# A graph layer, a linear-attention mixer and a routed feed-forward block on one core: the order of TensorE's work inside a step

## The chip, the cores and the metric

The kernel runs on one core of one Trainium2 chip. The metric is the device time of one execution in microseconds (us), as the median of several runs. The profile shows five engines: PE (TensorE, matrix products), DVE (VectorE), ACT (ScalarE), POOL (GpSimd) and SP (SyncE, which issues DMAs here). "PEld" is TensorE's weight load, which overlaps its products.

## What is computed

The input is 6250 nodes of 256 numbers and 200,000 edges, sorted by destination. The reference, cut to what matters:

```python
xn = layernorm(x)
# graph part: self-loops, symmetric norm dinv[src]*dinv[dst], then bias and ReLU
g = relu(segment_sum((xn @ W)[src] * norm, dst) + b)
# mixer: linear attention over all nodes, 8 heads, then a two-layer MLP
q, k = elu(q) + 1, elu(k) + 1
kv, ksum = k.T @ v, sum(k)                 # per head, over all nodes
t  = (q @ kv) / (q @ ksum + eps)
x1 = layernorm(t + xn);  m = layernorm(W2 @ gelu(W1 @ x1 + b1) + b2 + x1)
x  = x + g + m
# routed feed-forward: the best of 8 experts per node, limited capacity
x  = x + expert_ffn(layernorm(x))
```

## The kernel before

The nodes lie in 49 blocks of 128. `prepare` (the first 150 us) loads and normalises them, makes the table of transformed rows and sorts out which edges belong where. Then one long loop of **steps** does the graph part and the mixer together; routing and the experts follow it.

The graph part is done in two ways at once. For one half of the edge chunks the kernel makes small dense matrices: DVE compares codes with a ramp and so writes one-hot matrices (`one_hots`, tiles one_src and one_edge), TensorE multiplies them (`build`, tile p_b, L1401), ACT copies the counts to SBUF (`fill`, tile adj, L1827). Sixteen steps fill one group of 64 columns of `adj`; in the next sixteen steps TensorE multiplies that group with the node rows of all 49 blocks (`dense`, tile p_m, L1411: 49 products, none in the first two steps of a group, three or four in each of the other fourteen). There are 38 groups. ACT and DVE then move the sum out (`move`, tile rows_v, L2076), and TensorE brings it to its nodes (`combine`, L1423, in step 5 of a group). `turn_codes` (L1432) transposes the edge codes of a coming group. For the other half of the chunks POOL gathers table rows by indirect DMA into a ring of four buffers (L1324), DVE and ACT write a selection matrix (unit_sel, L2113 and L2000), and TensorE sums with it (`unit`, tile p_nd, L1564 and L1566). There are 220 such units, one in about 2.7 steps.

The **mixing products** are cut into 780 half-steps spread over 602 of the loop's steps, so a step has one or two, many of them without a product. A first pass over the blocks (`kv_half`, the first 120 steps) makes keys and values: transposes L1484, the product L1490, the running sum L1495, which needs DVE's keys (L2263). A second pass (`mix_half`) does the rest, for three blocks at a time in different phases: transposes L1440, attention L1456, transposes L1462, queries L1447, the two layers of the MLP L1470 and L1478. Each of them needs what ACT or DVE made of an earlier one: L1462 and L1447 share a PSUM tile with copies that ACT makes (L1784, L1756), L1478 needs ACT's gelu (L1763), L1440 needs DVE to be done with the queries (L2158).

The order on every engine is written out by hand: each engine has its own function `step(s)`, and queues are served in order. TensorE's runs, in one step, the mixing products, the dense products (and `combine` or `turn_codes` where due), the unit's products, and the build. The last product of the build counts up the semaphore `built`. It is by this semaphore alone that ACT and DVE learn that a mixing product is done: they wait until the build of that step is through (`steps_by`). `fill` and `one_hots` wait for it too, so the work of ACT and DVE for a step begins when the build of the step before ends.

Of the kernel before, what the change touches and what calls it, by code (L numbers as in the profile page):

```python
# [32 lines left out]
NV = 2 * NGD  # L33
# [59 lines left out]
def wait(eng, sem, value):  # L93

    if isinstance(value, int) and value <= 0:
        return
    eng.wait_ge(sem, value)
# [824 lines left out]
def edges_to_output(nc, sb, ps, sem, g):  # L922
# [34 lines left out]
    with ExitStack() as st:  # L957
# [103 lines left out]
        MOVE_AT, SEL_AT, COMBINE_AT, ADD_AT, TURN_AT, COPY_AT, CODE_AT = 0, 2, 5, 7, 9, 11, 13  # L1061
# [50 lines left out]
        def step_of(q):  # L1112

            return q * MIX_STEPS // NHALF

        def halves_at(step):

            return [q for q in range(step * NHALF // MIX_STEPS, min((step + 2) * NHALF // MIX_STEPS + 1, NHALF))
                    if step_of(q) == step]
# [9 lines left out]
        def units_at(step):  # L1129

            return [i for i in range(NGI) if unit_step(i) == step]
# [19 lines left out]
        def dense_range(j):  # L1151

            n = SPV - DENSE_AT
            return range(max(j - DENSE_AT, 0) * NBLK // n, max(j - DENSE_AT + 1, 0) * NBLK // n)
# [236 lines left out]
        def _(t_):  # L1391
# [3 lines left out]
            def build(n):  # L1395

                t_.wait_ge(one_src_ok, n + 1)
                t_.wait_ge(one_edge_ok, n + 1)
                wait(t_, filled, n - 1)
                for u in range(IB):  # L1400
                    mm = pe.matmul(p_b[n % 2][:, u * HI2:(u + 1) * HI2], one_src[:, n % ONER, :, u],  # L1401
                                   one_edge[:, n % ONER, :, u], start=True, stop=True)
                mm.then_inc(built, 1)

            def dense(k, j):

                for h in dense_range(j):
                    if h == 0:
                        t_.wait_ge(filled, (k + 1) * SPV)
                        wait(t_, moved, k)  # L1410
                    mm = pe.matmul(p_m[:], adj[:, k % 2, h, :], node16[:, h, :], start=(h == 0), stop=(h == NBLK - 1))  # L1411
                    if h == NBLK - 1:
                        mm.then_inc(dense_ok, 1)

            def combine(k):

                t_.wait_ge(moved, k + 1)
                t_.wait_ge(sel_ok, 2 * k + 2)
                if k > 0:
                    t_.wait_ge(summed, dense_sum[k - 1])  # L1420
                t_.wait_ge(codes_ok, min(k // 2 + 2, NGD))
                for a in range(2):
                    mm = pe.matmul(p_s[:, a * C:(a + 1) * C], sel[:, a, :], rows_v[:], start=True, stop=True)  # L1423
                mm.then_inc(combined, 1)

            def turn_codes(q):

                t_.wait_ge(coded, 2 * q + 2)
                if q > 1:
                    t_.wait_ge(summed, dense_sum[2 * q - 3])  # L1430
                for a in range(2):
                    mm = pe.transpose(p_s[:, a * P:(a + 1) * P], code_e[:, a, :], ident[:])  # L1432
                mm.then_inc(turned_codes, 1)
# [64 lines left out]
            def kv_half(it, k):  # L1498

                b, part = it * KVB + k // KSTEP, k % KSTEP  # L1500
                if part == 0 and b < NBLK:
                    kv_transposes(b)
                if part == 2:
                    if 0 < b <= NBLK:
                        kv_sums(b - 1, (b - 1) % 2, LAST if b == NBLK else P, b == 1, b == NBLK)
                    if b < NBLK:
                        kv_products(b)

            def mix_half(it, k):

                b = it - first_mix
                if k == X_AT and b < NBLK:
                    transposes_x(b)
                if k == A_AT and 0 <= b - 1 < NBLK:
                    attention(b - 1)
                if k == T_AT and 0 <= b - 2 < NBLK:
                    transposes_x1(b - 2)
                if k == Q_AT and b < NBLK:
                    queries(b)
                if k == H_AT and 0 <= b - 2 < NBLK:  # L1520
                    hidden(b - 2)
                if k == Y_AT and 0 <= b - 2 < NBLK:
                    output(b - 2)

            def step(s):

                T, j = divmod(s, SPV)
                for q in halves_at(s):
                    it, k = divmod(q, PER)
                    if it < NKV:  # L1530
                        kv_half(it, k)
                    else:
                        mix_half(it, k)
                if 1 <= T <= NV:
                    dense(T - 1, j)
                if 2 <= T and j == COMBINE_AT:
                    combine(T - 2)
                if T % 2 == 1 and T + 1 < NV and j == TURN_AT:
                    turn_codes((T + 1) // 2)
                for i in units_at(s):  # L1540
                    unit(i)
                if T < NV:
                    build(s)
# [11 lines left out]
            def unit(i):  # L1555

                if i == 0:
                    t_.wait_ge(line_out, 4)
                else:
                    t_.wait_ge(summed, unit_sum[i - 1])  # L1560
                t_.wait_ge(unit_scaled, i + 1)
                t_.wait_ge(landed[i % RING], 16 * GU * (i // RING + 1))
                for c in range(GU):
                    pe.matmul(p_g[:, 0:C], unit_sel[:, i % 2, 1, :, c], ring[:, i % RING, c, 0:C], start=(c == 0),  # L1564
                              stop=False)
                    mm = pe.matmul(p_g[:, 0:C], unit_sel[:, i % 2, 0, :, c], ring[:, i % RING, c, C:2 * C],  # L1566
                                   start=False, stop=(c == GU - 1))
                mm.then_inc(unit_ps, 1)
# [123 lines left out]
            for n in range(LASTSTEP):  # L1692
                step(n)
# [1015 lines left out]
```

## Time and profile before

| | |
|---|---|
| median of 3 runs | 2050.16 us (2050.07 to 2054.27) |
| the profiled execution | 2055.57 us, of which the span of the core's instructions is 2053.9 us |
| PE busy | 1754.7 us, 85% of the span |
| DVE, POOL, ACT busy | 73%, 54%, 51% of the span |
| keys and values, steps 0 to 119 | about 150 to 484 us |
| mixing pass, steps 120 to 607 | about 484 to 1523 us |
| what follows the loop's builds | about 1523 to 2054 us |

A busy share says how long an engine had something in it. What a change of order can move is idle time, so for each stretch the waits of an engine are read: who waited for whom, how long in total, how often, and the longest. In the listing in order of time, the bracket behind a row gives the idle time ahead of it and what ended it.

### The profile page before, as it was taken

The numbers are of one execution on the slowest core, as the hardware profiler recorded it, in microseconds if no ns is written. First come the engines' busy times: TensorE is split into PE (matmuls) and PEld (weight loads), VectorE is DVE, ScalarE is ACT, GpSimd is POOL, SyncE is SP. The second block draws the span as 40 slices with busy tenths as digits, with TensorE's granted clock in tenths as the row PEclk, the third lists the DMA queues.
The fourth block names the chain that finished last, engine by engine and source line by source line (L and its number), as shares of the span: only waits on it lengthen the run. The fifth ranks groups of instructions, "written<-read, shape, count | busy, mean of one in ns | idle before, by whom it ended". The sixth has DMA issues, their size and how long they took to land.

```text
span 2053.9 us, 35839 instructions
## 1 busy us (share of the span) xinstructions
PE 1754.7 (85%) x11331; PEld 1356.0 (66%) x11331; DVE 1497.2 (73%) x4795; ACT 1052.1 (51%) x2321; POOL 1113.8 (54%) x1125
## 2 busy tenths in 40 slices
PE   7718888889888888988888988888997769999997
PEld 6615555556666666666666666666666659998997
DVE  7864444446788788788888787888756857887886
ACT  2415445444555555555555555555433555565553
POOL 7315454446766667666676766676660033343441
PEclk9859999999999999999999999999995579999998
DMA  7243233233333333333333333333347442222320
GB/s 240 67 134 93 85 90 86 85 90 91 106 106 100 109 104 108 98 106 97 107 107 105 103 104 105 101 111 99 93 115 262 114 117 74 72 86 74 93 64 8
DMA packets 130920, 211.13 MB, mean 103 GB/s; under 512 B 31971, under 2 KB 95294, under 8 KB 130612
## 3 DMA queue, kind: packets, MB, share of 16 engines
q0 software_dynamic: 51408, 135.50, 23.3%
q1 hardware_dynamic: 64836, 62.89, 9.6%
q10 hardware_dynamic: 14496, 10.53, 1.6%
q8 instruction: 90, 1.47, 0.3%
q14 instruction: 90, 0.74, 0.1%
HBM read 177.83 MB, written 35.47 MB: 104 GB/s over the span
## 4 chain that ended last, share of the span: by engine, by line
PE 65%; DVE 13%; issue 7%; ACT 6%; DMA 2%; POOL 1%; DVEq 1%; ACTq 0%; SPq 0%; POOLq 0%
PE p_m L1411 14%; PE p_b L1401 8%; PE p_nd L1564 4%; PE p_y L1685 4%; PE p_q L1490 4%; PE p_nd L1566 4%; PE p_s L1685 4%; PE p_b L1671 3%; PE p_y L1478 2%; PE p_t L1447 2%; PE p_q L1596 2%; PE p_nd L1671 2%; PE p_m L1671 2%; PE p_y L1470 2%; PE p_y L1495 2%
## 5 line engine op out<-in xcount | busy, mean ns | idle before, releaser
L1324 POOL DMA_INDIRECT ring<-node_table,unit_src x880 | 884.7, 1005 | 488.7 <-PE p_nd L1566 244.9
L1827 ACT CAST adj<-p_b 128x392 f16<-128x392 f32 x608 | 294.1, 484 | 527.4 <-PE p_b L1401 517.3
L1411 PE MATMUL p_m<-node_halves,adj 128*128 128x512 f16 x1862 | 501.7, 387 | 2.2 <-DVE rows_v L2076 2.1
L2049 DVE TENSOR_TENSOR one_src<-iota,codes 128x512 bf16<-128x512 bf16 x608 | 254.5, 419 | 309.3 <-PE p_b L1401 305.0
L1401 PE MATMUL p_b<-one_edge,one_src 128*128 128x98 bf16 x2432 | 315.6, 266 | 1.7 <-DVE one_src L2049 1.0
L1401 PEld LDWEIGHTS p_b<-one_edge,one_src 128*128 128x128 bf16 x2432 | 239.0, 116 | 82.2 <-issue 12.5
L1411 PEld LDWEIGHTS p_m<-node_halves,adj 128*128 128x128 f16 x1862 | 185.5, 103 | 129.3 <-issue 24.9
L1564 PE MATMUL p_nd<-ring,unit_sel 128*128 128x256 f16 x880 | 210.0, 278 | 50.1 <-issue 37.5
L2049 DVE TENSOR_TENSOR one_edge<-iota,codes 128x392 bf16<-128x392 bf16 x608 | 216.5, 356 | 0.0
L1566 PE MATMUL p_nd<-ring,unit_sel 128*128 128x256 f16 x880 | 209.9, 278 | 0.0
L1378 POOL DMA_INDIRECT out_dram<-oo,slot_node x64 | 75.4, 1178 | 221.4 <-DVE oo L2537 209.4
L1564 PEld LDWEIGHTS p_nd<-ring,unit_sel 128*128 128x128 f16 x880 | 100.7, 114 | 93.3 <-issue 61.4
L1360 POOL DMA_INDIRECT rows<-node_features,slot_row x64 | 72.6, 1135 | 140.3 <-DVE slot_node L2658 121.2
L2000 ACT ACTIVATE unit_sel<-unit_sel 128x512 f16<-128x512 f16 x220 | 139.0, 632 | 14.5 <-DVE unit_sel L2113 14.0
L1566 PEld LDWEIGHTS p_nd<-ring,unit_sel 128*128 128x128 f16 x880 | 101.0, 115 | 16.1 <-issue 1.0
L2125 DVE TENSOR_TENSOR acc<-acc,p_nd 128x256 f32 x220 | 91.5, 416 | 17.3 <-PE p_nd L1566 6.8
L1490 PE MATMUL p_q<-wq_sb,xnT_m 128*128 128x512 f32 x196 | 96.5, 616 | 0.5 <-ACT xnT_m L1727 0.5
L2113 DVE TENSOR_TENSOR unit_sel<-iota,unit_code 128x512 f16<-128x512 bf16 x220 | 92.3, 420 | 0.0
L1447 PE MATMUL p_t<-xnT_m,wq_sb 128*128 128x128 f32 x392 | 54.8, 283 | 31.0 <-ACT x1T L1756 30.5
L1478 PE MATMUL p_y<-w2t_sb,gT 128*128 128x256 f32 x196 | 63.0, 451 | 19.1 <-ACT gT L1763 19.1
L1685 PE MATMUL p_s<-w2h,hTh 128*128 128x256 f32 x256 | 75.6, 295 | 3.0 <-DVE hTl L2545 3.0
L2545 DVE TENSOR_TENSOR hTl<-hbuf,hTh 128x978 fp32r<-128x978 f32 x64 | 75.4, 1179 | 2.2
(385 smaller groups left out, 3831.5 us busy)
## 6 DMA issues: line engine op xcount, KB each, us to landing
ring<-node_table,unit_src POOLq DMA_INDIRECT x880
xin<-in_x SPq DMA_DIRECT2D x98, 128.0 KB, 2.4
w1raw<-in_w SPq DMA_DIRECT2D x8, 1024.0 KB, 5.5
w2raw<-in_w SPq DMA_DIRECT2D x8, 1024.0 KB, 6.5
res<-in_x SPq DMA_DIRECT2D x7, 896.0 KB, 11.0
mixed_rows<-rows_out_m SPq DMA_DIRECT2D x49, 128.0 KB
res<-mixed_rows SPq DMA_DIRECT2D x7, 896.0 KB, 11.3
node_features<-res ACTq DMA_DIRECT2D x20, 256.0 KB, 2.7
```

The source lines that it names most:

```text
L1324: nc.gpsimd.indirect_dma_start(ring[:, i % RING, c, :], None, table, bass.IndirectOffsetOnAxis(unit_src[:, i, c:c + 1], 0)).then_inc(lande ...
L1401: mm = pe.matmul(p_b[n % 2][:, u * HI2:(u + 1) * HI2], one_src[:, n % ONER, :, u], one_edge[:, n % ONER, :, u], start=True, stop=True)
L1411: mm = pe.matmul(p_m[:], adj[:, k % 2, h, :], node16[:, h, :], start=(h == 0), stop=(h == NBLK - 1))
L1478: pe.matmul(p_y[:, 0:C], gT[:, a, :], w2t_sb[:, a, :], start=(a == 0), stop=(a == CH - 1))
L1490: pe.matmul(p_kv, xnT[:, a, :], wq_sb[:, a, C:3 * C], start=(a == 0), stop=(a == CH - 1))
L1564: pe.matmul(p_g[:, 0:C], unit_sel[:, i % 2, 1, :, c], ring[:, i % RING, c, 0:C], start=(c == 0), stop=False)
L1566: mm = pe.matmul(p_g[:, 0:C], unit_sel[:, i % 2, 0, :, c], ring[:, i % RING, c, C:2 * C], start=False, stop=(c == GU - 1))
L1671: mm = pe.matmul(e_f[c % 4][:, 0:NH[h]], w[:, a, j * P:(j + 1) * P], b[:, a, h * NH[0]:h * NH[0] + NH[h]], start=(q == 0), stop=(q == len( ...
L1685: mm = pe.matmul(e_y[t % 2][:, 0:C], h[:, j, t * P:(t + 1) * P], w[:, j, :], start=(q == 0), stop=(q == len(parts) - 1))
L1827: nc.scalar.copy(adj[:, n // SPV % 2, :, n % SPV * 2 * IB:(n % SPV + 1) * 2 * IB] .rearrange("p h (u r) -> p h u r", r=2), p_b[n % 2][:, 0 ...
L2000: nc.scalar.activation(unit_sel[:, i % 2, 1], unit_sel[:, i % 2, 0], ACT.Copy, scale=float(1 << UNIT_EXP)).then_inc(unit_scaled, 1)
L2049: V.tensor_tensor(tile[:, n % ONER], iota4[:, 0:m, :], codes[:, q % 2, a, at:at + IB].rearrange("p (m u) -> p m u", m=1) .broadcast_to([P, ...
```

## The change

In TensorE's `step`, the loop over the half-steps moves from the front to behind `dense`, `combine` and `turn_codes`. A step then runs the dense products, the mixing products, the unit's products and the build. Nothing is added or taken away; the queues of DVE, ACT, POOL and SP stay as they are.

```diff
             def step(s):
                 T, j = divmod(s, SPV)
+                if 1 <= T <= NV:
+                    dense(T - 1, j)
+                if 2 <= T and j == COMBINE_AT:
+                    combine(T - 2)
+                if T % 2 == 1 and T + 1 < NV and j == TURN_AT:
+                    turn_codes((T + 1) // 2)
                 for q in halves_at(s):
                     it, k = divmod(q, PER)
                     if it < NKV:
                         kv_half(it, k)
                     else:
                         mix_half(it, k)
-                if 1 <= T <= NV:
-                    dense(T - 1, j)
-                if 2 <= T and j == COMBINE_AT:
-                    combine(T - 2)
-                if T % 2 == 1 and T + 1 < NV and j == TURN_AT:
-                    turn_codes((T + 1) // 2)
                 for i in units_at(s):
                     unit(i)
                 if T < NV:
                     build(s)
```

TensorE's queue in the mixing pass, group 23, steps 14 and 15; p_m is the dense sum, p_t and p_y are mixing tiles, p_b is the build. Before:

```order
L1401 MATMUL p_b<-one_edge,one_src 128x98 x3
L1447 MATMUL p_t<-xnT_m,wq_sb 128x128 [waits m_x1T,m_xnT]
L1447 MATMUL p_t<-xnT_m,wq_sb 128x128 x3
L1411 MATMUL p_m<-node_halves,adj 128x512 x3
L1401 MATMUL p_b<-one_edge,one_src 128x98 [waits filled,one_edge_ok,one_src_ok]
L1401 MATMUL p_b<-one_edge,one_src 128x98 x3
L1470 MATMUL p_y<-x1T,w1t_sb 128x128 [waits m_ysum,m_gelu,m_x1T]
L1470 MATMUL p_y<-x1T,w1t_sb 128x128 x3
L1411 MATMUL p_m<-node_halves,adj 128x512 x4
```

The same two steps of the changed kernel:

```order
L1401 MATMUL p_b<-one_edge,one_src 128x98 x3
L1411 MATMUL p_m<-node_halves,adj 128x512 x3
L1447 MATMUL p_t<-xnT_m,wq_sb 128x128 [waits m_x1T,m_xnT]
L1447 MATMUL p_t<-xnT_m,wq_sb 128x128 x3
L1401 MATMUL p_b<-one_edge,one_src 128x98 [waits filled,one_edge_ok,one_src_ok]
L1401 MATMUL p_b<-one_edge,one_src 128x98 x3
L1411 MATMUL p_m<-node_halves,adj 128x512 x4
L1470 MATMUL p_y<-x1T,w1t_sb 128x128 [waits m_ysum,m_gelu,m_x1T]
L1470 MATMUL p_y<-x1T,w1t_sb 128x128 x3
```

The three or four dense products, which wait for nothing there, now stand between a build and the mixing product that waits for ACT. The same place in the pass over keys and values (group 2, step 13), before:

```order
L1401 MATMUL p_b<-one_edge,one_src 128x98 x3
L1495 MATMUL p_y<-v,kf 128x130 [waits k_k]
L1495 MATMUL p_y<-v,kf 128x130
L1490 MATMUL p_q<-wq_sb,xnT_m 128x512 [waits k_k,k_xnT]
L1490 MATMUL p_q<-wq_sb,xnT_m 128x512
L1411 MATMUL p_m<-node_halves,adj 128x512 x4
```

and in the changed kernel:

```order
L1401 MATMUL p_b<-one_edge,one_src 128x98 x3
L1411 MATMUL p_m<-node_halves,adj 128x512 x4
L1495 MATMUL p_y<-v,kf 128x130 [waits k_k]
L1495 MATMUL p_y<-v,kf 128x130
L1490 MATMUL p_q<-wq_sb,xnT_m 128x512 [waits k_k,k_xnT]
L1490 MATMUL p_q<-wq_sb,xnT_m 128x512
```

Here the dense products moved ahead of the sum that waits for DVE's keys (k_k).

## Rows read from the trace of the kernel before

**Rows 1.** The page: busy time of each engine over the span.

```profile
PE 1754.7 (85%) x11331; PEld 1356.0 (66%) x11331; DVE 1497.2 (73%) x4795; ACT 1052.1 (51%) x2321; POOL 1113.8 (54%) x1125
```

**Rows 2.** The page: the chain that ended last, by engine.

```profile
PE 65%; DVE 13%; issue 7%; ACT 6%; DMA 2%; POOL 1%; DVEq 1%; ACTq 0%; SPq 0%; POOLq 0%
```

**Rows 3.** Stretches: length, busy PE, PEld, DVE, ACT, POOL, PEclk, DMA share, GB/s.

```profile
150.00:484.00 334.00, 289.12 (x1645) 185.68 (x1644) 148.04 (x446) 159.95 (x418) 168.87 (x173) 0.98 0.30 87
484.00:1523.00 1039.00, 913.37 (x6377) 679.85 (x6376) 847.52 (x3007) 574.85 (x1246) 726.38 (x719) 0.97 0.36 104
```

**Rows 4.** PE's waits, 484 to 1523 us: us in total, times, longest.

```profile
PE p_nd L1564 <- issue: 33.6, 32, 2.6
PE p_t L1447 <- ACT x1T L1756: 30.5, 31, 1.4
PE p_t L1462 <- ACT xnT_m L1784: 19.9, 25, 1.8
PE p_y L1478 <- ACT gT L1763: 19.1, 16, 3.1
PE p_t L1440 <- DVE kf L2158: 8.8, 13, 2.0
PE p_nd L1564 <- DVE acc L2125: 6.6, 7, 1.9
PE p_nd L1564 <- DVE acc L2104: 2.3, 2, 1.8
PE p_m L1411 <- DVE rows_v L2076: 1.7, 2, 1.1
```

**Rows 5.** The same wait of PE, 150 to 484 us, then 150 to 192 us.

```profile
PE p_y L1495 <- DVE kf L2263: 40.2, 36, 3.1
...
PE p_y L1495 <- DVE kf L2263: 8.0, 7, 2.5
```

**Rows 6.** PE in order of time, steps 14 and 15 of group 23.

```profile
1044.49 0.52 PE L1401 MATMUL p_b<-one_edge,one_src 128*128 128x98 bf16 x4
1046.38 1.13 PE L1447 MATMUL p_t<-xnT_m,wq_sb 128*128 128x128 f32 x8 [1.38 <-ACT x1T L1756]
1047.35 0.81 PE L1411 MATMUL p_m<-node_halves,adj 128*128 128x512 f16 x3
1048.00 0.52 PE L1401 MATMUL p_b<-one_edge,one_src 128*128 128x98 bf16 x4
1048.34 1.09 PE L1470 MATMUL p_y<-x1T,w1t_sb 128*128 128x128 f32 x8
```

**Rows 7.** ACT in order of time, the same place.

```profile
1045.05 0.48 ACT L1827 CAST adj<-p_b 128x392 f16<-128x392 f32 x1 [1.78 <-PE p_b L1401]
1045.43 0.81 ACT L1756 ACTIVATE x1T<-p_t,col_ln1b,col_ln1g 128x128 f32<-128x128 f32 x2
```

**Rows 8.** PE in order of time, step 5 of group 23.

```profile
1025.97 1.03 PE L1411 MATMUL p_m<-node_halves,adj 128*128 128x512 f16 x4
1026.83 1.03 PE L1423 MATMUL p_s<-rows_v,sel 128*128 128x256 f32 x4
```

**Rows 9.** The page's groups: all dense products.

```profile
L1411 PE MATMUL p_m<-node_halves,adj 128*128 128x512 f16 x1862 | 501.7, 387 | 2.2 <-DVE rows_v L2076 2.1
```

**Rows 10.** Waits of DVE, ACT and POOL, 484 to 1523 us.

```profile
DVE one_src L2049 <- PE p_b L1401: 132.0, 132, 5.1
...
ACT unit_sel L2000 <- DVE unit_sel L2113: 9.3, 15, 1.6
...
POOL ring L1324 <- PE p_nd L1566: 123.8, 99, 4.6
```

**Rows 11.** ACT and PE in order of time around a unit that waits.

```profile
806.09 1.28 ACT L1793 ACT_TABLE_LOAD   x1
...
807.71 0.61 ACT L2000 ACTIVATE unit_sel<-unit_sel 128x512 f16<-128x512 f16 x1
...
808.42 0.38 PE L1564 MATMUL p_nd<-ring,unit_sel 128*128 128x256 f16 x1 [2.56 <-issue]
```

**Rows 12.** A short stretch behind it, columns as in rows 3.

```profile
808.00:811.40 3.40, 2.98 (x15) 2.32 (x16) 0.79 (x4) 1.93 (x5) 0.84 (x1) 0.51 0.13 39
```

## The prediction, on record before the changed kernel ran

> **What bounds the kernel now.** I read the profile from the whole to the step. The busy times [rows 1] and the chain that ended last [rows 2] name TensorE: 85% busy, and 65% of the chain. So the time is TensorE's work plus its idle time, and only idle time can move here, since the change keeps every product. The stretches [rows 3] show where it idles: from 150 to 484 us 334.0 - 289.1 = 45 us, from 484 to 1523 us 1039.0 - 913.4 = 126 us. The second stretch also shows that DVE is not far behind: 847.5 of 1039 us busy, and its wait for the build, which is its real slack, is 132.0 us [rows 10]. The lists of waits then name who ends TensorE's idle time. In the mixing pass four waits belong to mixing products: L1447 30.5 us, L1462 19.9, L1478 19.1, L1440 8.8 [rows 4]. In the pass over keys and values it is one, L1495, 40.2 us [rows 5]. The rest is the unit's wait, 33.6 + 6.6 + 2.3 us [rows 4].
>
> What such a wait is shows in order of time. The build of one step starts at 1044.49 and its unwaited follower would start 0.34 us later, as 1048.00 to 1048.34 shows [rows 6]. But the queries need x1T. ACT begins its step when that build ends, copies the counts at 1045.05 and then makes x1T from 1045.43, 0.81 us long [rows 7], and TensorE starts at 1046.38 after 1.38 us idle [rows 6]. Behind the blocked product stand three dense products that need nothing from ACT; they run from 1047.35 to 1048.00, 0.65 us [rows 6]. This is a round trip TensorE to ACT to TensorE, timed from the end of the build, and the queue has independent work behind it.
>
> **What the change moves, and what it costs.** No instruction is added or removed. Between a build and a mixing product now stand the step's dense products. The wait of a mixing product is counted from the build before, which does not move against it, so each wait should shrink by the length of the dense products, down to zero. Those who wait for a mixing product lose nothing by its later place, because ACT and DVE wait for the build at the end of the same step, and that ends no later.
>
> *The cover.* Three dense products take 0.65 us [rows 6], four take 1026.83 - 1025.97 = 0.86 [rows 8], so about 0.216 each. There are 1862 of them [rows 9], 49 in each group of 16 steps, none in two of them: on average 49 x 0.216 / 16 = 0.66 us a step. I take waits to fall on steps with and without them alike. Combine and turn_codes move ahead too and add some cover in one step of sixteen or fewer; I leave that out.
>
> *Ceiling for each line* (times x 0.66, no more than the total):
> - L1447: 31 x 0.66 = 20.5 of 30.5 us
> - L1462: 25 x 0.66 = 16.5 of 19.9 us
> - L1478: 16 x 0.66 = 10.6 of 19.1 us
> - L1440: 13 x 0.66 = 8.6 of 8.8 us
> - L1495: the first group has no dense products, which leaves the 7 waits and 8.0 us before 192 us as they are [rows 5]; 29 x 0.66 = 19.1 of 32.2 us
>
> Together 75.3 us. A wait shorter than its cover does not use all of it. The means of L1462 and L1440 (0.80 and 0.68 us) lie so near to the cover that many must be shorter, those of L1478 and L1495 (1.2 and 1.1) far above. I take 0.85 of the ceiling, 64 us; the ends for this factor are 0.65 and 1.
>
> *What the idle time leaves out.* From the start at 1044.49 the wait cost 1046.38 - 1044.49 - 0.34 = 1.55 us, the trace counts 1.38 [rows 6]: the end of the last build product runs out behind it, 0.17 us. There are 31 + 25 + 16 + 13 + 29 = 114 such waits; where the cover suffices this goes too, and I take half of them: 57 x 0.17 = 10 us, between 0 and 19. Gross 74 us.
>
> *What is given back.* First, DVE. Its free time in the mixing pass is 132.0 of 1039 us [rows 10, 3], 12.7%. Of the 74 us about 55 lie there (56.2 x 0.85 = 48 plus 7), which would leave (132 - 55) / (1039 - 55) = 7.8%. Waits behind a fuller queue grow about as that share falls, 1.6 times. The waits in which TensorE or ACT stand behind DVE today are 8.8 + 6.6 + 2.3 + 1.7 [rows 4] and 9.3 [rows 10], some 29 us; 0.6 of that is 17 us. Ends: nothing, and all 48 us (DVE keeps its present free time).
> Second, the first dense product of a group waits for DVE's rows_v. It now comes before that step's mixing product, which used to fill that time. It waited twice, 1.7 us [rows 4]; with 38 groups and often no mixing product in that step I take 3 us, between 0 and 38 x 1.0 = 38.
> Third, the unit. Its wait, for a selection matrix that ACT delivers late behind a table load of 1.28 us [rows 11], counts from the build as well, and the work ahead of it in the step is the same sum in another order. It neither gains nor loses; where a mixing wait in the same step used to cover it I take 2 us.
> POOL, off the path, has 123.8 us in which it waits for TensorE [rows 10], more than anything taken from that pass, so the gathers follow.
>
> *Sum.* 74 - 17 - 3 - 2 = 52 us. The profiled execution took 2055.6 us and would take about 2004. The median of the runs is 5.4 us lower, and I carry the saving over unchanged: 2050.2 - 52 = 1998 us. By stretch: keys and values 334 - (16 + 2.5) = 315 us, mixing pass 1039 - 55 + 22 = 1006 us.
>
> **The rivals.**
>
> *DVE becomes the bound.* For it: 132 us is all its slack, spread over steps of unlike length, so it may lag in the long ones long before the mean is used up. Against it: TensorE waited directly for a build's operands so rarely that they stand in no larger row [rows 4]. If two thirds of the mixing pass's gain return, 18.5 + 55/3 - 5 = 32 us stay at most; I put it at 25 us, 2025 us, its span 8 to 35 us of gain.
>
> *Fewer stretches at half clock: a larger gain.* Behind the unit's wait of 2.56 us [rows 11] the granted clock is 0.51 for some 3.4 us [rows 12], the lower of the two levels (1.2 of 2.4 GHz). The mean is 0.97 and 0.98 in the two stretches [rows 3], so 0.03 x 1039 + 0.02 x 334 = 38 us of TensorE's pace are lost that way. If two thirds of that went with the waits, the gain would be 52 + 25 = 77 us, 1973 us. Against it: the fall shown stands behind a unit's wait, which stays, while the mixing product's wait of 1.38 us had its three dense products run at 0.65 us behind it [rows 6]. The Trainium skill, "TensorE: Matmul & The Clock Gate", Part 1 on the clock gate, says that throttled is the default and that recent activity of the engine releases it. By that rule a TensorE with 60 us less idle time should fall less often, and the time would be the 1973 us above; the trace agrees for the long wait and does not for the common short one.
>
> *The same time.* The hidden waits could come back one for one at the next thing TensorE waits for, the unit: its rows are the largest single wait of the mixing pass, 33.6 us [rows 4]. That needs ACT to be the true pace. It is busy 575 of 1039 us [rows 3], which speaks against it. 2050 us.
>
> *Slower.* One mechanism: the first dense product of each group, in its third step, now blocks the mixing product of that step when rows_v is late. If DVE ran so far behind that this happened in all 38 groups, the cost is about a mixing product's length (1.0 us, as 1046.38 to 1047.35 [rows 6]) each, 38 us. It decides the sign once the gain elsewhere is below 38 us, so it needs the DVE rival at its worst as well: 2050 - 25 + 38 = 2063 us. Two waits in 38 today [rows 4] speak against it.
>
> **How the numbers follow.** Forecast (gain of 35 to 75 us, 1975 to 2015): 0.62. DVE bound: 0.22. Larger gain: 0.07. The same: 0.05. Slower: 0.04. The first three are all faster by more than 0.2% (4 us, about what a measurement of this kernel can tell from no change): 0.91, within 0.2% 0.05, slower 0.04. The range holds the forecast, most of the DVE case and half of the larger gain: 1972 to 2032 us.
>
> **What would show it.** Right: in the mixing pass L1462 and L1440 nearly gone from TensorE's waits, L1447 near 12 us, L1478 near 10, L1495 near 24; the unit's waits about as they are; DVE's wait for the build near 95 us. Wrong in the cover: those rows hardly smaller. Wrong in what is given back: they shrink as said, but waits on DVE (acc, rows_v, one_src, kf) or the unit's grow by as much, and DVE's wait for the build falls far below 80 us. The clock: a granted clock above 0.98 in the mixing pass with rows at half clock gone.

## The result, and the profile after

The changed kernel takes 1983.25 us (median of 4 runs, 1979.22 to 1985.68); the kernel before took 2050.44 us beside it. The ratio is 0.9656, with a 95% interval of 0.9639 to 0.9673. That is 67 us faster by the medians and 71 us by the ratio, where 52 us were forecast (1998 us, with 1972 to 2032 as the range).

The page of the changed kernel, busy time over the span, which is now 1983.2 us [rows 1]:

```profile
span 1983.2 us, 35839 instructions
...
PE 1736.1 (88%) x11331; PEld 1359.2 (69%) x11331; DVE 1492.5 (75%) x4795; ACT 1052.7 (53%) x2321; POOL 1120.0 (56%) x1125
```

The same instructions ran; TensorE is busy 88% in place of 85%. Now the two passes, between the same three marks in both traces (the first build, the build of step 120, the last build). In the kernel before they lie at 149.8, 482.0 and 1522.6 us, so the passes took 332 and 1041 us. Its mixing pass between these marks, then both passes of the changed kernel, columns as in rows 3:

```profile
482.00:1522.60 1040.60, 914.97 (x6389) 681.07 (x6388) 849.47 (x3016) 575.83 (x1249) 727.58 (x721) 0.97 0.36 104
```

```profile
146.60:459.70 313.10, 284.05 (x1631) 186.02 (x1630) 146.09 (x438) 158.87 (x414) 167.13 (x170) 0.98 0.32 92
459.70:1447.60 987.90, 897.98 (x6390) 681.93 (x6389) 845.22 (x3016) 575.82 (x1249) 731.03 (x722) 0.98 0.38 109
```

The pass over keys and values lost 19 us (forecast 18.5), the mixing pass 53 us (forecast 33). What lies before the first build (147 for 150 us) and behind the last (536 for 531 us) moved by 3 to 4 us; over the profiles of the eleven experiments below these two stretches scatter from 145 to 150.5 and from 532 to 537 us, so I ascribe nothing there to the change.

TensorE's waits in the mixing pass of the changed kernel, to be held against rows 4, and then the one of the pass over keys and values, against rows 5 (us in total, times, longest):

```profile
PE p_nd L1564 <- issue: 38.9, 41, 2.3
PE p_t L1447 <- ACT x1T L1756: 11.2, 19, 1.3
PE p_y L1478 <- ACT gT L1763: 9.2, 10, 2.0
PE p_nd L1564 <- DVE acc L2125: 9.0, 8, 2.4
PE p_t L1462 <- ACT xnT_m L1784: 6.4, 12, 1.0
PE p_t L1440 <- DVE kf L2158: 4.5, 4, 2.0
PE p_m L1411 <- DVE rows_v L2076: 3.9, 4, 1.5
PE p_nd L1564 <- DVE acc L2104: 2.4, 2, 1.8
...
PE p_y L1495 <- DVE kf L2263: 24.2, 21, 2.7
```

The four waits of mixing products fell from 78.3 to 31.3 us, L1495 from 40.2 to 24.2. The unit's waits rose from 42.5 to 50.3, that of the first dense product from 1.7 to 3.9. The waits of the others in the mixing pass, against rows 10:

```profile
DVE one_src L2049 <- PE p_b L1401: 84.9, 92, 3.0
...
ACT unit_sel L2000 <- DVE unit_sel L2113: 11.9, 17, 2.1
...
POOL ring L1324 <- PE p_nd L1566: 54.3, 56, 2.7
```

DVE and POOL have less time to spare, and neither has run out of it. The middle row is no spare time: there ACT waits for DVE's half of the selection matrix, and somewhat longer than before. And this is the place of rows 6 and 7, step 14 of group 23, in order of time, first TensorE and then ACT:

```profile
991.60 0.53 PE L1401 MATMUL p_b<-one_edge,one_src 128*128 128x98 bf16 x4
991.95 0.83 PE L1411 MATMUL p_m<-node_halves,adj 128*128 128x512 f16 x3
993.50 1.13 PE L1447 MATMUL p_t<-xnT_m,wq_sb 128*128 128x128 f32 x8 [0.73 <-ACT x1T L1756]
...
992.16 0.49 ACT L1827 CAST adj<-p_b 128x392 f16<-128x392 f32 x1 [1.67 <-PE p_b L1401]
992.55 0.81 ACT L1756 ACTIVATE x1T<-p_t,col_ln1b,col_ln1g 128x128 f32<-128x128 f32 x2
```

The queries start 993.50 - 991.60 = 1.90 us behind the start of the build; before it was 1046.38 - 1044.49 = 1.89 us. The round trip is as long as it was. What changed is that three dense products are through when it ends, and the idle time is 1.38 - 0.73 = 0.65 us shorter, the length of these three.

This place is no exception. All five lines together have 65 waits that stand at the same step in both traces. Measured from the start of the build ahead of it, the product starts at the same distance in both, in 56 of the 65 to within 0.02 us.

### The profile page after: what moved, and what is told of

It is laid out like the page before. It is cut to its first block, busy times and chain, and to the rows that moved or that the text cites. A ratio compares the mean times of both kernels' runs of the same rounds, so it can differ in the third digit from the quotient of the medians.

```text
span 1983.2 us, 35839 instructions
## 1 busy us (share of the span) xinstructions
PE 1736.1 (88%) x11331; PEld 1359.2 (69%) x11331; DVE 1492.5 (75%) x4795; ACT 1052.7 (53%) x2321; POOL 1120.0 (56%) x1125
## 4 chain that ended last, share of the span: by engine, by line
PE 65%; DVE 15%; issue 6%; ACT 4%; DMA 1%; POOL 1%; DVEq 1%; ACTq 0%; SPq 0%; POOLq 0%
PE p_m L1411 13%; PE p_b L1401 8%; PE p_y L1685 5%; PE p_q L1490 5%; PE p_nd L1564 4%; PE p_s L1685 4%; PE p_b L1671 4%; PE p_nd L1566 4%; PE p_m L1671 2%; PE p_nd L1671 2%; PE p_y L1478 2%; DVE one_src L2049 2%; PE p_q L1596 2%; DVE one_edge L2049 2%; PE p_y L1495 1%
## 5 line engine op out<-in xcount | busy, mean ns | idle before, releaser
L2000 ACT ACTIVATE unit_sel<-unit_sel 128x512 f16<-128x512 f16 x220 | 139.0, 632 | 17.0 <-DVE unit_sel L2113 16.6
L1685 PE MATMUL p_y<-w2h,hTh 128*128 128x256 f32 x256 | 75.4, 294 | 0.0
L1685 PE MATMUL p_y<-w2l,hTh 128*128 128x256 f32 x256 | 73.0, 285 | 0.0
```

The lines of the kernel that those rows point to most:

```text
L1685: mm = pe.matmul(e_y[t % 2][:, 0:C], h[:, j, t * P:(t + 1) * P], w[:, j, :], start=(q == 0), stop=(q == len(parts) - 1))
L2000: nc.scalar.activation(unit_sel[:, i % 2, 1], unit_sel[:, i % 2, 0], ACT.Copy, scale=float(1 << UNIT_EXP)).then_inc(unit_scaled, 1)
```

## The experiments

Theory: a mixing product's wait is a round trip counted from the build, and whatever independent work stands between build and product is taken off it. Rivals: that the loop as a whole runs better (a higher clock, an earlier dense sum); and, for what the gain is limited by, DVE.

All ratios are to the kernel before, with 95% intervals; the kernel before took 2052.4 to 2053.1 us beside e1 to e11. The edits are shown against the changed kernel unless the text says otherwise, and "..." marks lines left out.

| run | median, us | ratio |
|---|---|---|
| changed kernel | 1983.3 | 0.9656 (0.9639 to 0.9673) |
| e1 new order in keys and values only | 2029.1 | 0.9880 (0.9857 to 0.9903) |
| e2 new order in the mixing pass only | 2004.8 | 0.9770 (0.9748 to 0.9792) |
| e3 two dense products ahead | 2005.3 | 0.9769 (0.9748 to 0.9790) |
| e4 mixing behind the unit too | 2004.6 | 0.9764 (0.9743 to 0.9785) |
| e5 order of before, less DVE work | 2043.3 | 0.9960 (0.9943 to 0.9977) |
| e6 new order, less DVE work | 1980.7 | 0.9656 (0.9640 to 0.9672) |
| e7 new order, SEL_LEAD 3 | 1937.9 | 0.9448 (0.9432 to 0.9464) |
| e8 as e4, SEL_LEAD 3 | 1934.0 | 0.9419 (0.9401 to 0.9436) |
| e9 order of before, SEL_LEAD 3 | 2005.1 | 0.9762 (0.9739 to 0.9785) |
| e10 new order in 41 steps with hardly a wait | 2054.1 | 1.0003 (0.9991 to 1.0014) |
| e11 as e7, more units in keys and values | 1939.7 | 0.9444 (0.9425 to 0.9463) |

### Each pass alone

In both, `mixing` holds the loop over the step's half-steps; it runs ahead of the dense products where `early` is true (the order of before) and behind them elsewhere. The condition of e1 is shown; that of e2 is its opposite.

```diff
+                early = s >= NKV * PER * MIX_STEPS // NHALF
+                if early:
+                    mixing()
                 if 1 <= T <= NV:
                     dense(T - 1, j)
...
+                if not early:
+                    mixing()
```

> The new order only in the first 120 steps (keys and values); the mixing pass as before. Cover theory (dense products run while the wait, counted from the build, goes on): the pass over keys and values goes from 332 to about 313 us as in the changed kernel, all else stays, 2050 - 19 = 2031 us, and TensorE's wait L1495 is near 24 us. If the gain came from the whole loop running closer together (clock, DVE), the part would give clearly less than its 19 us.

> The new order only from step 120 on. Cover theory: the mixing pass takes 988 us as in the changed kernel in place of 1041, 2050 - 48 = 2002 us, so that the two parts add up to the whole 67 us. Rival (the parts help or hinder each other): the sum of the two parts misses 67 us by more than 10.

Measured: 25 us by the ratio for the one, 47 us for the other (19 and 48 expected); together 72 us, where the whole gave 67 to 71, so the parts add up within the intervals. The 25 us of e1 lie above the 19 expected; its mixing pass, in the order of before, is 4 us shorter than that of the kernel before, with no less idle time (128 for 126 us). The traces are clearer than the times. The two passes of e1, then those of e2, columns as in rows 3:

```profile
147.70:460.80 313.10, 284.11 (x1633) 186.02 (x1631) 146.17 (x438) 158.87 (x414) 167.31 (x170) 0.98 0.32 92
460.80:1497.50 1036.70, 908.35 (x6388) 678.37 (x6387) 848.90 (x3016) 576.71 (x1249) 728.96 (x721) 0.98 0.37 104
```

```profile
146.20:483.60 337.40, 292.24 (x1632) 185.93 (x1631) 146.16 (x438) 158.66 (x414) 167.31 (x171) 0.96 0.30 85
483.60:1470.60 987.00, 896.85 (x6390) 681.26 (x6388) 845.63 (x3016) 575.26 (x1249) 730.24 (x721) 0.98 0.38 109
```

Each pass takes the time that belongs to its own order (313 or 332 to 337 us, 987 or 1037 to 1041 us), whatever the other does. The gain is local.

### Less cover, and no wait to cover

In e3 `dense` takes a range of the step's products: the first two stand ahead of the mixing products, the rest behind, and `combine` and `turn_codes` stay behind too. Against the kernel before:

```diff
-            def dense(k, j):
+            def dense(k, j, lo, hi):
...
-                for h in dense_range(j):
+                for h in dense_range(j)[lo:hi]:
...
+                if 1 <= T <= NV:
+                    dense(T - 1, j, 0, 2)
                 for q in halves_at(s):
...
                 if 1 <= T <= NV:
-                    dense(T - 1, j)
+                    dense(T - 1, j, 2, 4)
```

> Only the first two dense products of a step stand ahead of its mixing products, the others behind. Cover theory: cover of 0.43 us in place of 0.65 to 0.86. Taking each wait of the kernel before with its 0.17 us of run-out and giving it no more than that gives 43 us, against 69 us with all of them ahead: 2050 - 42 = 2008 us. Rival (what counts is that a product stands between build and mixing product at all, or that the dense sum is done earlier): all 67 us, or none.

In e10 the condition of `early` is that the step's mixing work is anything but the first layer of the MLP alone:

```diff
+                early = [q % PER for q in halves_at(s) if q // PER >= NKV and q % PER in (X_AT, T_AT, Q_AT, H_AT, Y_AT)] != [H_AT]
```

> The new order only in the 41 steps whose one mixing product is the first layer of the MLP (L1470), which hardly ever waited (0.4 us in all); every other step as before. Cover theory: nothing to cover there, so the time stays at 2050 us within 3 us. Rival (it is the earlier dense sum or the later mixing product itself that helps): about 41 of some 260 steps with a mixing product, 8 to 11 us faster.

With two products ahead 47 us were gained (42 expected of 69), not all and not none. TensorE's waits of mixing products lie between the two orders, in the mixing pass and then in keys and values:

```profile
PE p_t L1447 <- ACT x1T L1758: 19.0, 25, 1.3
PE p_y L1478 <- ACT gT L1765: 14.4, 15, 2.8
PE p_t L1462 <- ACT xnT_m L1786: 10.1, 16, 1.4
...
PE p_y L1495 <- DVE kf L2265: 28.7, 26, 2.7
```

And where the product does not wait (e10), the new order is worth nothing: 1.0003, with an interval of about 0.1%. So neither the later mixing product nor the earlier dense sum is of value in itself. The gain follows the length of the cover, and only where there is a wait. The traces before and after say the same wait by wait: if each wait falls by the dense products of its own step (0.216 us each), but no further than to zero, the mixing pass loses 45 us and the other pass 16; they lost 47 and 16. `combine` and `turn_codes`, which moved ahead as well, stood in front of 12 of the 121 waits and add about 1 us.

### More cover: behind the unit

```diff
+                for i in units_at(s):
+                    unit(i)
                 for q in halves_at(s):
...
-                for i in units_at(s):
-                    unit(i)
                 if T < NV:
                     build(s)
```

> The mixing products behind the unit too: dense, unit, mixing, build. Cover theory: the 0.87 us of a unit cover more of what is left of the mixing waits (about 55 us in the changed kernel) in one step of 2.7, some 15 us; but the unit, whose wait is counted from the build as well, loses the mixing product that covered it, so its waits of 50 us grow by 5 to 20. Net 1975 to 1990 us. If the unit's wait were not counted from the build, it would stay at 50 us and the time would be near 1968.

This fell outside what I expected: 2005 us, slower than the changed kernel by 21 us. In the mixing pass:

```profile
PE p_nd L1564 <- issue: 61.9, 57, 3.1
PE p_nd L1564 <- DVE acc L2125: 13.3, 12, 2.5
PE p_t L1447 <- ACT x1T L1756: 7.6, 12, 1.3
PE p_y L1478 <- ACT gT L1763: 3.9, 6, 1.3
PE p_nd L1564 <- DVE acc L2104: 3.9, 3, 1.8
...
PE p_t L1462 <- ACT xnT_m L1784: 3.1, 7, 0.9
```

The mixing products did gain what the theory says (14.5 us there, 4 us in the other pass), the unit lost more: its waits are 79 us, 29 more than in the changed kernel, where I had allowed 5 to 20. The kind of effect was right, its size not. It shows that the mixing products had been the unit's cover.

### Is it DVE that takes back part of the gain?

```diff
-                nc.vector.tensor_tensor(x1r[:, c % 2, :], x1r[:, c % 2, :], g["bias_b"]["b2"][:], ALU.add
+                nc.vector.tensor_tensor(x1r[:, c % 2, 0:2], x1r[:, c % 2, 0:2], g["bias_b"]["b2"][:, 0:2], ALU.add
...
-                    nc.vector.scalar_tensor_tensor(yn[:], yn[:], sqd[:, b:b + 1], g["bias_b"]["ln2g"][:], ALU.mult,
+                    nc.vector.scalar_tensor_tensor(yn[:, 0:2], yn[:, 0:2], sqd[:, b:b + 1], g["bias_b"]["ln2g"][:, 0:2], ALU.mult,
...
```

The bias of the last layer norm is cut in the same way. Both runs leave out this part of the result; their times say only what room on DVE is worth.

> The order of before, and three of DVE's operations for each block of the mixing pass (the bias of x1, the scale and the bias of the last layer norm, 0.42 to 0.48 us each) done on 2 of 256 columns only, so those parts of the result are left out; some 50 us less of DVE's work in the mixing pass. If DVE is not the pace, the time stays within 5 us of 2050.

> The changed order with the same three DVE operations left out on all but 2 columns. Theory that DVE's fuller queue is what takes back part of the gain (the step of the prediction that took 17 us): a gain here of 8 to 17 us over the changed kernel, 1966 to 1975 us, clearly more than the same relief gives in the order of before. Rival (DVE still has room and the unit's wait hangs on ACT alone): the same small gain in both orders, 1980 us here.

The theory of 8 to 17 us falls. The relief gave some 8 us in the order of before, somewhat more than the 5 us I allowed. In the new order the ratio is 0.9656, as without it, and the median 2.6 us lower; with these intervals up to some 5 us may hide in that. The mixing passes of e5 and of e6 show what there is:

```profile
480.10:1507.20 1027.10, 906.39 (x6388) 678.67 (x6387) 813.91 (x3016) 575.34 (x1249) 717.99 (x722) 0.98 0.37 105
```

```profile
461.70:1444.00 982.30, 896.60 (x6389) 682.49 (x6388) 810.94 (x3016) 575.43 (x1249) 717.71 (x722) 0.98 0.39 110
```

DVE's work fell by 34 to 36 us, less than the 50 planned. TensorE's idle time is 120.7 us in e5, 4.9 less than in the kernel before, and 85.7 us in e6, 4.2 less than in the changed kernel. So room on DVE is worth the same few microseconds of idle time in both orders, as the rival says, and the new order did not make it scarcer to TensorE. DVE did get the room, as its wait for the build in the mixing pass of e6 shows against 84.9 above, while TensorE's waits for the selection matrix and x1T stay as they are in the changed kernel:

```profile
DVE one_src L2049 <- PE p_b L1401: 110.3, 111, 2.9
```

```profile
PE p_nd L1564 <- issue: 37.9, 40, 2.3
PE p_t L1447 <- ACT x1T L1756: 11.0, 18, 1.3
```

### The unit's wait, and a version that beats both

SEL_LEAD says how many steps ahead of the unit DVE writes its selection matrix; ACT's copy comes one step later.

```diff
-        SEL_LEAD, ADD_LAG = 2, 1
+        SEL_LEAD, ADD_LAG = 3, 1
```

> The changed order with SEL_LEAD 3 in place of 2: DVE and ACT write a unit's selection matrix one step (about 2 us) earlier. Theory: the unit's wait, 50 us in the mixing pass of the changed kernel, is ACT being late by 1 to 2.5 us behind a table load or a queue of its own, so a step of lead takes most of it; the part that waits for DVE's acc (11 us) stays: 1983 - 35 = 1948 us. Rival (the matrix is no earlier because DVE or ACT have no time for it): no gain, 1980 us or more.

> SEL_LEAD 3 and the mixing products behind the unit (dense, unit, mixing, build). Theory: in the run with that order alone the unit lost its cover (waits 51 to 80 us in the mixing pass) and the mixing products gained 15 us. With the unit's matrix early its need for cover is gone, so the 15 to 20 us of cover for the mixing products remain: 1930 to 1938 us, faster than SEL_LEAD 3 alone. Rival (the unit's wait stays): slower than the changed kernel, about 2000 us.

> The order of before with SEL_LEAD 3. Theory that the mixing product's wait and the unit's wait are two round trips, each counted from the build and each with its own cure: the units' 47 us of waits go here as they do in the changed order (where SEL_LEAD 3 brought 45 us), 2005 to 2012 us, and the new order is worth 67 to 70 us with SEL_LEAD 3 as it is without. Rival (POOL's gathers or DVE are the next bound and already close): the changed order would add clearly less than 60 us to this kernel.

With a step of lead the new order takes 1937.9 us, 45 us less than without, where 35 were expected. By the traces 39 us of it lie in the mixing pass and 8 in the pass over keys and values. TensorE's waits in its mixing pass, then POOL's:

```profile
PE p_y L1478 <- ACT gT L1763: 11.7, 10, 3.0
PE p_nd L1564 <- DVE acc L2125: 11.6, 11, 2.3
PE p_t L1447 <- ACT x1T L1756: 11.1, 18, 1.3
```

```profile
POOL ring L1324 <- PE p_nd L1566: 7.6, 25, 0.3
```

The row that named no releaser, 38.9 us, is down to 0.5 us: those waits were for ACT's half of the selection matrix. The trace of the changed kernel confirms it, for in all 41 of them TensorE starts 0.10 us behind the end of ACT's copy (L2000). Alone, in the order of before (e9), the same edit gave 48 us, so 2005.1 - 1937.9 = 67 us are still what the new order is worth. The two cures are nearly independent, as their ratios say too: 0.9656 x 0.9762 = 0.943, measured 0.9448, which is within the intervals.

With the matrix early, the order that failed in e4 costs nothing any more: e8, at 1934.0 us, has the lowest median of all, with an interval that just touches that of e7. In the mixing pass the two are alike (949.0 and 948.8 us). That e8 does not gain 15 us over e7 there has a row of its own. The unit now waits 24.6 us, for 11.6 in e7, for DVE to take the previous sum out of the same PSUM tile:

```profile
PE p_nd L1564 <- DVE acc L2125: 24.6, 24, 2.3
```

### Is POOL now the pace?

```diff
+        EARLY, MIX_FROM = 46, NKV * PER * MIX_STEPS // NHALF
+        SEL_LEAD, ADD_LAG = 3, 1
...
-            return UNITS_FROM + i * (UNITS_TO - UNITS_FROM) // (NGI - 1)
+            if i < EARLY:
+                return UNITS_FROM + i * (MIX_FROM - UNITS_FROM) // EARLY
+            return MIX_FROM + (i - EARLY) * (UNITS_TO - MIX_FROM) // (NGI - 1 - EARLY)
```

MIX_FROM is 120, the step at which the mixing pass begins.

> The changed order with SEL_LEAD 3, and 46 in place of 38 of the 220 units in the pass over keys and values. Theory that POOL's gathers are now the pace of the mixing pass (with SEL_LEAD 3 it waits only 7.6 us for TensorE there, 124 before): 8 units of about 5.3 us less there, of which the seven us of TensorE's work that move along come back in the other pass: 1938 - 10 to 20 us, 1918 to 1930. Rival (TensorE's remaining waits on ACT and DVE are the pace, POOL only just keeps up): 1935 us or more.

No: 1939.7 us, no gain. The mixing pass of e7, then that of e11:

```profile
452.20:1401.00 948.80, 889.71 (x6389) 684.27 (x6387) 844.10 (x3015) 573.64 (x1249) 730.11 (x718) 0.98 0.40 113
```

```profile
466.70:1406.00 939.30, 881.18 (x6326) 676.54 (x6325) 837.92 (x2997) 569.24 (x1240) 701.71 (x693) 0.99 0.39 111
```

The units moved: the mixing pass is 10 us shorter and the other 12 us longer (317 for 305). What left the mixing pass is TensorE's own work on them; its idle time there is 59 us in e7 and 58 in e11. POOL had room again, without use to TensorE:

```profile
POOL ring L1327 <- PE p_nd L1569: 37.1, 34, 5.5
```

Those 59 us of idle time in the mixing pass of e7 are many small waits, nearly all on ACT and DVE.

## Why the prediction was right, and where it was not

*The mechanism: right.* e1, e2, e3 and e10 bear out the reason: the gain is local, follows the length of the cover, and is nil where there is next to no wait. Nearly all the round trips of the 65 waits that stand in both traces are as long as they were.

*The cover: right in sum, partly by luck.* 16 us were forecast from L1495, and it fell by 16.0. 48 us were forecast from the four waits of the mixing pass, and they fell by 47.0. But the factor 0.85 was chosen by eye, and line by line it missed: L1447 fell by 19.3 us, where its ceiling times 0.85 is 17.4, and L1440 by 4.3 in place of 7.3, which partly cancel. The rows named in advance came out at 11.2 (12 forecast), 9.2 (10) and 24.2 (24). Two rows were named wrongly: L1462 and L1440 were to be nearly gone, and kept 6.4 and 4.5 us. For L1462 the factor itself would have left 6 us, so there the sign did not fit the sum. For both, I had waits fall on all steps alike: three of the four that L1440 has left (0.85 to 2.0 us) and five of the six longest of L1462 (0.55 to 0.86 us) stand in the first two steps of a group, where there are no dense products.

*The run-out of the build: right, as far as it can be counted.* There are 15 fewer waits in the first pass and 85 - 45 = 40 fewer in the second; at 0.17 us each, a figure from one place, that is 9.4 us, against 10 forecast.

*What is given back: the term for DVE was wrong.* The step said that waits behind DVE grow by 1.6 as its free share falls, and took 17 us. The free share did fall, to 84.9 of 987.9 us, 8.6% (7.8% in the step; the sign said 95 us). The waits behind it, L1440, the two acc rows, rows_v and ACT's wait for unit_sel, were 28.7 us in sum and are 31.7. In that sum L1440 fell by 4.3, since it is a mixing product itself and got cover; the others grew by 7.3, from 19.9 to 27.2, 1.4 times. Of these 7.3 us, 2.6 are ACT's and not TensorE's, and the rest stands in the terms for the unit and the first dense product below, so the step counted part of the cost twice. That a fuller DVE is behind the growth is not shown either: in e6, with more room for DVE, TensorE's idle time fell by 4.2 us, no more than in the order of before (4.9). A likely reason, which no run isolates, is that the selection matrix and the one-hots are made a step or two ahead, so DVE may lag by that much before TensorE waits.

*The unit: mis-sized.* 2 us were forecast, 7.8 measured. That its wait is counted from the build was right; that it "neither gains nor loses" was not. When the mixing product ahead of it waits less, TensorE arrives at the unit earlier and waits there. e4 shows this in large, and e7 that the wait hung on ACT's copy being late. *The first dense product: right*, 2.2 us against 3. POOL was rightly left out: even at 7.6 us of waiting it was not the pace (e11).

*The clock: left out of the sum, and about 10 us of the gain.* Idle time fell by 36 us in the mixing pass, the pass by 53; 7 us of the rest are run-out, which leaves about 10. The granted clock there was 0.97 before and 0.98 after. In the traces' clock records 58 us of that pass stood at half clock (1.2 of 2.4 GHz) before, in 14 stretches, and 37.5 us after, in 9; half of the difference is 10 us. The Trainium skill, "TensorE: Matmul & The Clock Gate", Part 1, has the throttle released by activity. The direction agrees, but how much of the 10 us the new order earns stays open: with the order of before in that pass e10 (but for its 41 steps) had 55 us at half clock and e1 only 41, so from 2 to all 10 of them. The rival's 25 us did not come.

*The sum.* Between the two traces the gain is 71 us: 63 of waits and 9 of run-out, less 11 given back, and the 10 of the clock. So of the 19 us beyond the forecast 11 are the cost that was put too high (22 us) and most of the rest is the clock. By the medians the gain is 67 us, since the profiled execution of the kernel before lay 5 us above its median and that of the changed kernel 2 us.

*The rivals.* DVE did not become the bound (e6). Slower, or the same, would have needed waits to come back one for one; 11 of 63 us did.

## What to carry to other kernels

Where a queue is served in order and a product waits for a round trip through another engine, look at what stands behind it: independent work moved in front takes its own length off the wait, no more, and only where there is one. It is not free: whatever the moved work or the wait used to cover can come to wait itself (the unit, 7.8 us here and 29 more in e4). Count the wait from the event that starts the round trip, not from where the engine stands; then each wait can be costed apart, and so can the next one in the same step that loses its cover. Do not price a fuller queue on a neighbour by its free share alone: here DVE's fell from 12.7% to 8.6%, and giving some back brought no more than before. And where a result comes late from a neighbour's queue, see whether it can be made a step earlier: SEL_LEAD 3 was worth two thirds of this change.

## What I had not expected

The regularity: the round trip TensorE to ACT to TensorE took 1.89 us before and 1.90 us after at the same step, in two executions that differ by 3% in time, and most of the other waits kept theirs as closely. And that 34 us less of busy time on DVE in the mixing pass (811 in e6 for 845 us) gave TensorE only 4 us of idle time back, on an engine that is busy 86% of it.
